# Four graph layers on one core: engine orders from an event model, and triangular duplicate sums

## What was changed

The lists no longer come from starting times that are added up stage by stage. `plan()` now runs an event model: each step has a cost, a due time and the steps that it waits for, an engine takes the most urgent step that is ready, and what it takes becomes its list. The costs are new, mostly shorter, numbers. GpSimd's order comes from the same run: after a layer's first add its remaining pulls are spread over all but the last four groups, where before at least 3 or 4 pulls went between two groups' adds. The writes of the second layer's initial sums begin only when the copy of the node table has landed.

In all layers a tile's sums are taken over its own and the later tiles of its group (10 pairs of tiles, 30 matmuls, instead of 16 pairs and 48). In the last two layers the matrices of equal keys are made for these pairs only: 1280 columns in three windows of PSUM instead of 2048 in four.

```diff
-PULL, ADD, LAND = 1.3, 7.6, (2.6, 2.6, 0.0, 2.6)
-COPIED = 85.0
-PULLS = (3, 4, 4, 4)
+PULL, ADD, LAND, LANDED = 1.3, 7.75, (1.7, 2.0, 0.0, 1.7), 2.2
+COPIED, COPY_PULL = 88.0, 2.7
+SIGNAL, LOADED, STORED = 0.15, (5.0, 5.0, 7.0, 6.0), 7.0
+FIRST, PERIOD, MARGIN = (95.0, 45.0, 50.0, 42.0), (12.6, 13.0, 13.3, 13.0), 5.0
+LATEST = 4
...
+WHOLE = (("bits", 0.6, 0.6), ("equal0", 0.6, 0.7), ("equal1", 0.6, 0.7), ("equal2", 0.6, 0.7), ("equal3", 0.6, 0.7),
+         ("strict", 1.9, 0.7), ("seen", 0.5, 0.2))
+LOWER = (("bits", 0.6, 0.6), ("equal02", 0.6, 0.7), ("equal1", 0.35, 0.45), ("equal3", 0.6, 0.7))
+MATCH = (WHOLE, WHOLE, LOWER, LOWER)
+LOWER_AT = (0, DUMP, P, 2 * DUMP)
+IN_WINDOWS = ("turn hot", "equal02", *(x[0] for x in WHOLE))
...
+EDGE_STAGES = ([("message", "DVE", 0.8), *PARTS],
+               [("centre", "DVE", 1.2), *norm_stages(0.5, 0.6, 0.3), ("norm", "DVE", 0.9), ("spill", "ACT", 0.4),
...
+    def put(what, cost, due, after, release=0.0):
+        cost_of[what], urgency[what], ready[what] = cost, due, release
+        left = [(other, delay) for other, delay in after if other not in ended]
+        for other, delay in after:
+            if other in ended:
+                ready[what] = max(ready[what], ended[other] + delay)
+        missing[what] = len(left)
+        for other, delay in left:
+            followers.setdefault(other, []).append((what, delay))
+        if not left:
+            at(ready[what], "ready", what)
+
+    def finish(what, now):
+        ended[what] = now
+        for other, delay in followers.pop(what, ()):
+            ready[other] = max(ready[other], now + delay)
+            missing[other] -= 1
+            if not missing[other]:
+                at(max(now, ready[other]), "ready", other)
+
+
+    def chain(layer, kind, k, stages, due, after, release=0.0):
+        late, front = sum(x[2] + SIGNAL for x in stages), None
         for name, engine, cost in stages:
-            if name in ("turn gamma", "turn weight"):
-                slot = math.ceil(start / APART)
-                while slot in products:
-                    slot += 1
-                products.add(slot)
-                start = slot * APART
-            put(start, engine, layer, kind, k, name)
-            start += cost
-            ends[name] = start
-        return ends, start
-
-    now, matched = 8.0, 0.0
+            what = (engine, layer, kind, k, name)
+            needs = list(after.get(name, ()))
+            if front and name not in SIDE_BRANCH:
+                needs.append((front, SIGNAL))
+            if k:
+                needs.append(((engine, layer, kind, k - 1, name), 0.0))
+            put(what, cost, due - late, needs, 0.0 if front else release)
+            late -= cost + SIGNAL
...
+    def may(what):
+        engine, layer, kind, k, stage = what
+        if stage in IN_WINDOWS and engine == "PE":
+            return len(windows) - count["emptied"] < 2
+        if (stage in IN_WINDOWS or stage == "copy hot") and engine == "ACT":
+            return windows[count["entered"]] == (layer, kind, k, stage.replace("copy", "turn"))
+        if stage in ("turn gamma", "turn weight"):
+            return len(turned) == count["copied"]
+        if stage in ("copy gamma", "copy weight"):
+            return count["copied"] - count["made"] < 2
+        if stage in ("gamma", "weight"):
+            return turned[count["made"]] == (layer, kind, k, stage) and count["made"] == count["taken"]
+        return True
+
+    def dispatch(now):
+        for engine, of in waiting.items():
+            if busy[engine]:
+                continue
+            for entry in sorted(of):
+                what = entry[1]
+                if may(what):
+                    break
+            else:
+                continue
+            of.remove(entry)
+            busy[engine] = True
+            orders[engine].append(what[1:])
+            stage = what[4]
+            if stage in IN_WINDOWS and engine == "PE":
+                windows.append(what[1:])
+            elif stage in IN_WINDOWS or stage == "copy hot":
+                count["entered"] += engine == "ACT"
+            elif stage in ("turn gamma", "turn weight"):
+                turned.append((*what[1:4], stage[5:]))
+            at(now + cost_of[what], "free", what)
+
+    def free(what, now):
+        busy[what[0]] = False
+        stage = what[4]
+        if what[0] == "ACT" and (stage in IN_WINDOWS or stage == "copy hot"):
+            count["emptied"] += 1
+        for name, of in (("copied", ("copy gamma", "copy weight")), ("made", ("gamma", "weight")), ("taken", ("take gamma", "take weight"))):
+            count[name] += stage in of
+        finish(what, now)
...
+    def group(layer, g, due):
+        gg = GROUPS * layer + g
+
+        def of(engine, back, stage):
+            if gg < back:
+                return []
+            n = gg - back
+            return [((engine, n // GROUPS, "group", n % GROUPS, stage), SIGNAL)]
+
+        steps = MATCH[layer]
+        late, front = sum(max(x[1:]) + SIGNAL for x in steps) + 3.0, None
+        for name, pe, act in steps:
+            needs = [(front, SIGNAL)] if front else of("PE", SAME, "sums") + of("PE", 1, "equal3")
+            if not front and g == 0 and layer == 1:
+                needs.append((("DVE", 0, "bits", 1, "bits"), SIGNAL))
+            if name in ("equal0", "equal02"):
+                needs.append((("ACT", layer, "group", g, "bits"), SIGNAL))
+            if name == "seen":
+                needs += [(("ACT", layer, "group", g, x), SIGNAL) for x in ("equal3", "strict")]
+            front = ("PE", layer, "group", g, name)
+            put(front, pe, due - late, needs, 0.0 if layer or g else 16.0)
+            late -= max(pe, act) + SIGNAL
+            put(("ACT", layer, "group", g, name), act, due - late - act, [(front, SIGNAL)])
+        if layer < 2:
+            put(("DVE", layer, "group", g, "aim"), 0.4, due - 1, [(("ACT", layer, "group", g, "seen"), SIGNAL)] + of("DVE", 1, "aim")[:gg < 98])
+        b = batch_of(g)
+        put(("PE", layer, "group", g, "sums"), 1.5, due - 2.1,
+            [(("ACT", layer, "group", g, "equal3"), SIGNAL), (("DVE", layer, "edge", b, "rest"), SIGNAL),
+             (("ACT", layer, "edge", b, "part0"), SIGNAL), (("ACT", layer, "edge", b, "part1"), SIGNAL)]
+            + of("ACT", 2, "stage") + of("PE", 1, "sums"))
+        put(("ACT", layer, "group", g, "stage"), 0.35, due - 0.5,
+            [(("PE", layer, "group", g, "sums"), SIGNAL)] + ([(("added", gg - STAGED), SIGNAL)] if gg >= STAGED else []))
...
+    def chunk(layer, j, due, release, head):
+        frees, fills, first = BULK_FREES[layer], BULK_FILLS[layer], BULK_STAGES[layer][0][0]
+        needs = [(("SP", layer, "bulk", j - 1, "load"), 0.0)] if j else head
+        after = {first: [(("SP", layer, "bulk", j, "load"), LOADED[layer])]}
+        if j >= BUFFERS:
+            needs.append((("DVE", layer, "bulk", j - BUFFERS, frees), SIGNAL))
+            after[first].append((("ACT", layer, "bulk", j - BUFFERS, "store"), SIGNAL))
+            after.setdefault(fills, []).append((("ACT", layer, "bulk", j - BUFFERS, "store"), STORED))
+        put(("SP", layer, "bulk", j, "load"), 0.8, release, needs, release)
+        chain(layer, "bulk", j, BULK_STAGES[layer], due, after)
...
+        def pull_next():
+            gb = BATCHES * layer + batch_of(pulled // GROUP)
+            old = gb - ROW_BUFFERS
+            return pulled < TILES and (old < 0 or ("DVE", old // BATCHES, "edge", old % BATCHES, FREES_ROWS[old // BATCHES]) in ended)
+
+        def enough():
+            spread = math.ceil((TILES - head_pulls) * g / (GROUPS - LATEST))
+            return not pull_next() or not g or pulled >= min(TILES, head_pulls + spread)
+
+        def group_next():
+            return (("ACT", layer, "group", g, "stage") in ended and (layer > 1 or ("DVE", layer, "group", g, "aim") in ended)
+                    and now >= added + LAND[layer] and (layer or now >= COPIED))
+
+        landing = 0.0
+        while g < GROUPS or not idle:
+            if idle:
+                if g < GROUPS and group_next() and enough():
+                    pool_order.append((layer, "group", g))
+                    head_pulls = head_pulls or pulled
+                    idle, added = False, now + ADD
+                    at(added, "pool", None)
+                    at(added + LAND[layer], "poke", None)
+                    at(added + max(LAND[layer], 3.0), "done", ("added", GROUPS * layer + g))
+                    g += 1
+                elif pull_next():
+                    pool_order.append((layer, "pull", pulled))
+                    b = batch_of(pulled // GROUP)
+                    if pulled == tiles_of(b)[0]:
...
+WINDOWS = [x for x in ORDERS["PE"] if x[3] in IN_WINDOWS]
...
-        same = sb("same", [P, SAME, GROUP, DUMP], bf16)
+        same = sb("same", [P, SAME, GROUP * DUMP], bf16)
...
```

(110 more changed lines are left out.)

103 lines of the change are left out of this document (83 added, 20 removed).

## The computation

```python
def _layernorm(x, axis=-1, eps=1e-05):
    m = jnp.mean(x, axis=axis, keepdims=True)
    v = jnp.var(x, axis=axis, keepdims=True)
    return (x - m) / jnp.sqrt(v + eps)
...
    def _L0_gnn_ref(x, edge_index, edge_weight):
...
        msgs = x[src] * edge_weight[:, None]
        out = jax.ops.segment_sum(msgs, dst, num_segments=NUM_NODES)
        return out

    def _L1_gnn_ref(h, edge_index, edge_attr, distances, atom_z, node_mult, batch, W1, b1, W2, b2, emb, adaptW, gamma, beta):
...
        gate = jax.nn.silu(edge_attr @ W1.T + b1) @ W2.T + b2
...
        adapt_logit = jnp.sum(ei * (ej @ adaptW.T), axis=-1, keepdims=True)
        gate = gate + adapt_logit
...
        msg = gate * h[dst] * (cw * mj)[:, None]
        agg = jax.ops.segment_sum(msg, src, num_segments=N)
        tot = jax.ops.segment_sum(mj, src, num_segments=N)
        agg = agg / jnp.clip(tot, 1e-08, None)[:, None]
        x = h + agg
...
    def _L2_gnn_ref(inputs, edge_row, edge_col, edge_val, weight, bias):
...
        msgs = edge_val[:, None] * inputs[edge_col]
        agg = jax.ops.segment_sum(msgs, edge_row, num_segments=N_NODES)
        return agg @ weight + bias

    def _L3_gnn_ref(x, edge_index, W, b):
...
        deg = jax.ops.segment_sum(jnp.ones(src.shape, dtype=x.dtype), dst, num_segments=N)
        dinv = jnp.where(deg > 0, jax.lax.rsqrt(deg), 0.0)
        norm = dinv[src] * dinv[dst]
        h = x @ W
        msg = h[src] * norm[:, None]
        out = jax.ops.segment_sum(msg, dst, num_segments=N)
        return out + b
...
    x = _layernorm(x + _L0_gnn_ref(x, edge_index, edge_weight), axis=-1)
    x = _layernorm(x + _L1_gnn_ref(x, edge_index, edge_attr_40, edge_weight, node_type_119, node_vec, batch0, L1_gnn_W1, L1_gnn_b1, L1_gnn_W2, L1_gnn_b2, L1_gnn_emb, L1_gnn_adaptW, L1_gnn_gamma, L1_gnn_beta), axis=-1)
    x = _layernorm(x + _L2_gnn_ref(x, src, dst, edge_weight, L2_gnn_weight, L2_gnn_bias), axis=-1)
    x = _layernorm(x + _L3_gnn_ref(x, edge_index, L3_gnn_W, L3_gnn_b), axis=-1)
    return x
```

## Baseline

| | |
|---|---|
| median of 3 executions | 3010.28 us (3005.03 to 3011.36) |
| profiled execution, its time / its span | 3002.2 us / 3000.5 us |
| busy: GpSimd (POOL), TensorE (PE), VectorE (DVE), ScalarE (ACT) | 70%, 66%, 53%, 47% |
| mean granted TensorE clock | 0.585 |
| last stage, after the last scatter-add | 153 us, of which VectorE is busy 143.0 us |
| DMA engines' busy share, 60 to 85 us and 85 to 100 us | 0.89 and 0.18 (the copy of the node table runs in the first) |

### One profiled run, no edit

How to read it: one execution, slowest core, us unless ns; L and a number is a source line. 1 busy time by engine, 2 the same in 40 slices (tenths; PEclk the granted TensorE clock), 3 DMA queues, 4 the chain that set the end, 5 groups by cost and what they waited for, 6 DMA issues and landing times. The chain is left out here.

```text
span 3000.5 us, 48247 instructions
## 1 busy us (share of the span) xinstructions
PE 1976.1 (66%) x18048; PEld 1353.1 (45%) x18048; DVE 1597.5 (53%) x3208; ACT 1412.8 (47%) x2732; POOL 2106.3 (70%) x1582
## 2 busy tenths in 40 slices
PE   2778888887355555657587777777757777777600
PEld 1445454444223333333465555655445555555500
DVE  3211101001756566664678767765376666656499
ACT  2444444444344444445356555555534445545343
POOL 6487777776778778776787777765678888887600
PEclk9855555555555555555567766655566566666555
DMA  8535444442766676764799888876765555555499
GB/s 289 146 67 116 97 88 96 98 96 23 231 195 161 185 200 192 208 181 77 110 119 113 111 95 103 115 89 85 51 199 142 146 155 147 151 145 143 80 392 369
DMA packets 384321, 435.44 MB, mean 145 GB/s; under 512 B 266730, under 2 KB 293162, under 8 KB 383578
## 3 DMA queue, kind: packets, MB, share of 16 engines
q1 hardware_dynamic: 86874, 271.57, 27.4%
q0 software_dynamic: 137984, 49.47, 21.9%
q10 hardware_dynamic: 159232, 111.32, 15.5%
HBM read 224.78 MB, written 228.40 MB: 151 GB/s over the span
## 5 line engine op out<-in xcount | busy, mean ns | idle before, releaser
L838 PE MATMUL ps<-key_bits 17*128 17x512 bf16 x784 | 404.0, 568 | 364.5 <-ACT key_bits L656 260.8
L665 ACT ACTIVATE same<-ps,less 128x512 bf16<-128x512 f32 x784 | 513.1, 683 | 239.6 <-PE ps L838 224.2
L575 POOL DMA_INDIRECT table<-to_add,src_to x196 | 319.7, 1631 | 150.5 <-ACT to_add L609 98.9
L575 POOL DMA_INDIRECT table<-to_add,dst_to x196 | 317.0, 1617 | 148.8 <-issue 84.8
L799 PE MATMUL ps<-parts,same 128*128 128x49 bf16 (+1 forms) x9408 | 412.3, 215 | 13.8 <-ACT same L665 9.1
L799 PEld LDWEIGHTS ps<-parts,same 128*128 128x128 bf16 x9408 | 402.2, 118 | 35.6 <-issue 22.6
L575 POOL DMA_INDIRECT sums<-to_add,src_to x196 | 320.3, 1634 | 88.9 <-issue 76.9
L575 POOL DMA_INDIRECT sums<-to_add,dst_to x196 | 327.0, 1668 | 78.0 <-issue 59.8
L838 PEld LDWEIGHTS ps<-key_bits 17*128 17x128 bf16 x784 | 63.1, 100 | 623.0 <-ACT key_bits L656 306.1
L873 PE MATMUL ps<-wide,turned 96*128 96x96 f32 x1176 | 234.3, 372 | 69.5 <-ACT turned L641 69.4
L993 DVE SCALAR_TENSOR_TENSOR aim_tmp<-dst_seen,dst_dump 128x4 f32<-128x4 f32 x49 | 8.0, 163 | 509.2 <-ACT dst_seen L661 509.2
(11 more groups left out here) (165 smaller groups left out, 3586.9 us busy)
## 6 DMA issues: line engine op xcount, KB each, us to landing
table<-bulk_rows SPq DMA_DIRECT2D x56, 1015.0 KB
bulk_rows<-table SPq DMA_DIRECT2D x56, 1015.0 KB
table<-nodes ACTq DMA_DIRECT2D x8, 2548.0 KB
bulk_rows<-table SPq DMA_DIRECT2D x56, 364.0 KB
sums<-bulk_rows SPq DMA_DIRECT2D x56, 343.0 KB
bulk_rows<-sums SPq DMA_DIRECT2D x56, 343.0 KB
table<-bout ACTq DMA_DIRECT2D x56, 343.0 KB
sums<-bulk_rows SPq DMA_DIRECT2D x56, 336.0 KB
```

The lines of the kernel that those rows point to most:

```text
L575: pool.indirect_dma_start(out=to, out_offset=bass.IndirectOffsetOnAxis(ap=key[:, t:t + 1], axis=0), in_=to_add[:, gg % STAGED, k * width:( ...
L665: act.activation(same[:, gg % SAME, int(stage[5]), :], filled, ACT.Relu, bias=less_16[:, :]).then_inc(s_emptied, 1)
L838: last = pe.matmul(fill(m), lhsT=key_bits[:, gg % 2, j * P:(j + 1) * P], rhs=key_bits[:, gg % 2, :], start=True, stop=True)
```

## A guess before measuring

GpSimd's queue was taken to bound the four message layers. First layer -38, third -47, second and fourth -5 and -8 us gave -98; with 8 us back for slips, -90: 2920 us predicted, range 2865 to 2985.

## On the chip

New time over old: 0.9485, so faster.

The changed kernel takes 2852.51 us (median of four, 2847.95 to 2858.48) against 3007.66 us: a ratio of 0.9485, 95% interval 0.9461 to 0.9509. The forecast was 2920 us with 2865 to 2985. The profiled execution took 2849.6 us.

What follows compares the result with a forecast made beforehand.

Steps and rivals of the forecast that it cites:

- GpSimd's queue bounds the layers: All four message layers: GpSimd's queue, which issues every gather and every scatter-add, sets their time.
- the triangular parts hardly matter: TensorE's sums: 30 of a group's 48 matmuls stay, 0.8 of 2.1 us a group go; no gain credited.
- The first layer, forecast at -38 us: First message layer: adds begin 25 to 30 us earlier and some 10 us are regained behind that, -38 us.
- some 10 us behind that: First layer, after its earlier first add: some 10 us regained, part of the layer's -38 us.
- 28 gathers: Third layer: about 28 of its 196 gathers precede the first add, leaving 602 us of work for 48 periods.
- The third layer, forecast at -47 us: Third message layer, with 98.9 us of waits for staged sums: comes within 30 us of its floor, -47 us.
- the floor that put its waits at 76 us: Third layer: 602 us of GpSimd work would fill 48 group periods; the measured 678 us hold 76 more.
- The DMA limit that I feared: Third layer: may not shorten so far, as its DMA engines are busy 93% of its first half.
- The second and fourth layers, forecast at -13 us: Second and fourth layers, near the queue's own rate: give 5 and 8 us by spreading their gathers.
- The even spread of the gathers: Second and fourth layers: spread gathers cover the landing of each add, giving 5 and 8 us.
- The 8 us held back for slips: Whole kernel: 8 us given back for stages that slip against the plan, turning -98 into -90 us.
- The way to the other side: Last three layers: if durations differ, 147 groups each wait about 1 us more, nothing regained, 3157 us; slower chance 0.08.

## Afterwards

### Why the prediction was wrong

**The main cause of the outcome.** The kernel is 155 us faster because GpSimd, which issues all gathers and scatter-adds, hardly waits for staged sums any more: 192 us of such waits before, 23 after, with landing waits 22 us up. The lists from the event model do this: before, in 94 of the 192 us the sums were ready and ScalarE's list had not come to the copy that stages them. With the new lists and the whole, untriangular sums and matrices the kernel took 2849.2 us, a ratio of 0.9492 against 0.9485 for the full change.

**That GpSimd's queue bounds the layers: right.** It is busy for 2106 us before and 2110 after; what changed is its idle time.

**That the triangular parts hardly matter: right for this kernel, not in general.** With the old lists they alone gave 42 us (2959.1 against 3001.4). With the new lists they gave nothing that can be measured, because the sums are then staged 11 to 37 us ahead and TensorE's saving ends in its own waits (152.0 us before the sums, 13.8 us before the change).

**The first layer, forecast at -38 us: -82.4 us. This is the step that failed:** the term for what the layer regains behind its earlier start. The start was right: 25 to 30 us earlier was said, 34.7 us measured. With gates and look-ups put back to the beginning the first add started at 117.9 us instead of 92.6 us and the kernel took 2876.5 us, so some 24 to 27 us of the gain are theirs. In that run GpSimd waited 39.0 us for row buffers (22.8 in the kernel before, 14.8 in the changed one) and not for the first staged sums, as the kernel before also did for 20.5 us. The other 9 us of the start were not isolated. The term "some 10 us behind that" came without a working, and it was mis-sized: it measured 47.7 us. Two readings went wrong.

- I took 28 gathers to stand before a layer's first add, as many as the row buffers hold. In GpSimd's order it was 60 in the first layer and 43 in the third, since buffers come free again while the first sums are made. From its first add's start to its last one's the first layer so holds 195 adds at 1.92 us and 136 gathers at 1.31 us, 552 us in all: 69 of its 621 us were waits. In the third layer 195 adds at 1.93 us and 153 gathers at 1.37 us make 586 us, so 92 of 678 were waits, not 76. Summed group by group, the waits are 69 and 91 us.
- I took the first layer's waits from the line "waits for staged sums", 55.6 us. Of these, 20.5 us lie ahead of its first add, and within its adds the label shows only part: 32.0 us stand under it, 30.5 us under "issue", 4.7 us under VectorE. So 67 us within the adds were waits for staging, and after the change none is. The waits within the adds fell from 69 to 12 us, and five more gathers stand between them; that leaves the 47.7 us.

**The third layer, forecast at -47 us: -72.8 us**, of which 58.7 us within its adds and 14.1 us in the gap before them. The mechanism was the one named, and the term was under-sized, with the floor that put its waits at 76 us and not 91. The waits went down to 16 us, not to 30 as forecast, and ten more gathers stand between the adds. The DMA limit that I feared did not hold it back: the engines' share rose from 0.84 to 1.00 and the layer shortened all the same.

**The second and fourth layers, forecast at -13 us: +4.3 us.** The gaps before them shrink by 25.3 us, as fewer gathers stand in front (24 and 21, not 33 and 29), and the adds take 29.6 us longer with these gathers between them and, in the second layer, 38.3 us of landing waits instead of 24.6. The even spread of the gathers, which I credited, brings nothing: with the old spacing rule in the model the kernel took 2835.0 us, a ratio of 0.9444.

**The 8 us held back for slips were not needed.** The way to the other side, that slips against the assumed durations cost every group 1 us more, did not come.

**Model or durations?** Neither alone is enough. The old plan with the new durations took 3072.6 us, slower than before. The model with the old durations took 2958.1 us: its staging waits were 4 us, but with engines that it believes fuller than they are it bunches the gathers and lengthens the gaps between layers, and landing waits came to 195 us. As I read it, the model's way of listing gives the lead: an engine takes any step that is ready as soon as it is free, while the old plan puts the sums 8 us before their adds and never asks whether the engine is free. The durations keep GpSimd's own order even. The first of these two runs also moved a few steps within their chains, and this was not tried apart.

**Is it just the lead?** No. The old plan with sums and staging listed 20 us earlier took 3067.1 us. The lead did not come about in the first and third layers (0.9 and 1.3 us on the chip): other steps in these lists hold the sums and, above all, ScalarE's copy, which was what was missing in 78 of their 158 us of waits. Conversely, with only two staging buffers the changed kernel loses about 1% and no more. The lead is what a good list leaves behind, not something that can be set in a bad one.

**What stays open.** Which engine's list matters most was not tried by a run; the trace puts 94 of the 192 us at ScalarE's, but a copy that comes at once could have met the next slip. Why landings take longer in the second layer when steps are moved was not isolated: with no gather between two groups the next adds start about 2.5 us after the last one's end, and with two gathers between them, in the model with the old durations, 8.9 us after it (medians of that layer). That the old plan's long durations served as slack for the queueing that it leaves out is argued from the slower run with short ones, not shown.

### What to carry to other kernels

When every engine runs a fixed list, look at the distance between a producer's end and its consumer's start: a median near the semaphore's own delay (0.8 us here) means that each slip of any list is paid in full, and making the producer cheaper buys only part of it. Make the lists with a model in which an engine does one step at a time and takes what is ready, and give it measured durations: either half alone was worth little or did harm here. Before sizing a queue's floor, count in its order what really stands before the first item, and look under "issue" for waits: what a gap there has over the plain 0.30 us is no fixed cost.

### What the runs showed of the hardware

The granted TensorE clock of the first layer's adds was 0.51 before and 1.00 after, the two levels of 1.2 and 2.4 GHz, and it made no difference that can be seen. With the new orders and whole sums it was 0.51, and the adds took 575.0 us instead of 573.3. The same matmuls, in the changed kernel from 100 to 660 us and then in the kernel before from 130 to 740 us (busy us, mean ns | idle before):

```profile
L1053 PE MATMUL ps<-key_bits 17*128 17x512 bf16 x158 | 88.4, 609 | 38.1 <-ACT key_bits L866 19.2 <-ACT same L877 12.7 <-ACT hot_turned L858 6.0
L1012 PE MATMUL ps<-parts,same 128*128 128x49 bf16 x1290 | 61.6, 218 | 15.8 <-ACT to_add L819 15.3 <-ACT same L877 0.6
```

```profile
L799 PE MATMUL ps<-parts,same 128*128 128x49 bf16 x2269 | 102.3, 218 | 0.0
L838 PE MATMUL ps<-key_bits 17*128 17x512 bf16 x184 | 99.4, 594 | 47.0 <-ACT key_bits L656 28.9 <-ACT same L665 12.4 <-ACT hot_turned L648 5.4
```

218 ns at either level, and 609 against 594 ns: the record of the clock and the records of the matmuls, whose ends the profile models, do not agree here, and in this kernel no time can be argued from that clock alone. Four executions of the kernel with the old spacing rule say the same: at a mean clock of 0.678 one took 2837.9 us, and at 0.561 to 0.570 the others took 2833.8 to 2835.3 us. Before the first add, up to which the clock was 1.00 in both kernels, TensorE was busy for 51.8 of 127.3 us and 51.1 of 92.6 us.

A group of adds lands later than its last instruction ends. At the end of the first layer after the change, with no gathers between two groups, the next group's first add waits some 2.1 to 2.7 us more than the plain gap of 0.30 us:

```profile
641.29 1.55 POOL L785 DMA_INDIRECT table<-to_add,dst_to  x1 [3.02 <-DMA table<-to_add,dst_to]
650.84 1.55 POOL L785 DMA_INDIRECT table<-to_add,dst_to  x1 [2.43 <-issue]
660.35 1.55 POOL L785 DMA_INDIRECT table<-to_add,dst_to  x1 [2.38 <-DMA table<-to_add,dst_to]
```

The Trainium skill, page "Perfetto Trace Analysis", section "DMA Instruction — SWDGE (GPSIMD)", says that the profiler's end of such an instruction is the end of making descriptors and not of moving data; these waits agree.
